# Set-up of a graph layer on eight cores: first loads and products by halves of K, low parts on VectorE

### Which function is being tuned?

```python
Wh = h @ W
e = Wh @ a_src + (Wh @ a_dst).T
...
BCdt = Wh @ W_bcdt + b_bcdt
B, C, dt = jnp.split(BCdt, 3, axis=1)
Asm = jax.nn.softmax(dt + A[None, :], axis=1)
ab = Asm * B @ abp_w + abp_b
hs = Wh * ab
hz = hs @ W_hz + b_hz
h_part, z = jnp.split(hz, 2, axis=1)
hs = (h_part * jax.nn.silu(z) + h_part * D) @ out_w + out_b
c_proj = C @ cp_w + cp_b
hs = hs * (1.0 + c_proj)
```

### What does the change do?

The loads, the high parts and the first products (`project`) go by halves of K and serve both groups before the second half, with two and three filler matmuls between them. All low parts of weights move from GpSimd to VectorE, those of `W_bcdt` in two pieces, `dt` ahead of `b`. The load of `W_hz` goes out one scan chunk earlier. The lists of TensorE, ScalarE and VectorE are reordered: `wd_row`, `constants`, `c_row` and `scores(1)`, `scores(2)` come later, `ab` comes ahead of the low parts of the state, `out_part(0, ...)` is cut at 2 and 3 in place of 1 and 2, and in the attention `g_low(1)` comes behind the last two state blocks.

```diff
@@ -65,12 +65,11 @@
-HIGH_AT = {"W": 1, "W_bcdt": 3, "W_hz": 4}
-LOW_AT = {"W": ("low_v", 2), "W_bcdt": ("low_p", 1), "W_hz": ("low_p", 3)}
-
-
-JOBS = [("wh", 0), ("wd", 0), ("wh", 1), ("wc", 0), ("dt", 0), ("b", 0), ("dt_turn", 0), ("dt", 1), ("b", 1), ("s", 0), ("dt_turn", 1), ("a_turn", 0), ("c", 0),
-        ("abp", 0), ("s", 1), ("a_turn", 1), ("c", 1), ("abp", 1), ("hz0", 0), ("hz1", 0), ("hz2", 0), ("hz3", 0),
+HALVES = {"W": 1, "dt": 3, "b": 4, "W_hz": 5}
+
+
+JOBS = [("wh", 0), ("wh", 1), ("wd", 0), ("dt", 0), ("wc", 0), ("b", 0), ("dt_turn", 0), ("dt", 1), ("b", 1), ("s", 0), ("dt_turn", 1), ("c", 0), ("a_turn", 0),
+        ("s", 1), ("abp", 0), ("a_turn", 1), ("c", 1), ("abp", 1), ("hz0", 0), ("hz1", 0), ("hz2", 0), ("hz3", 0),
...
         for k in range(FK):
             sp.dma_start(raw["W"][:, k], d["W"][k * P:(k + 1) * P, :]).then_inc(sem[f"in_W{k}"], 16)
-            xt(0, (k,))
+            for g in range(GROUPS):
+                xt(g, k)
         sp.dma_start(col[:, :], d["columns"]).then_inc(sem["in_col"], 16)
         sp.dma_start(wt_sb[:, :, :], d["wt"].rearrange("(k p) c -> p k c", p=P)).then_inc(sem["in_wt"], 16)
-        xt(1)
+        weight("W_bcdt")
         sp.dma_start(wct[:, :], d["wct"]).then_inc(sem["in_wct"], 16)
-        weight("W_bcdt")
         sp.dma_start(abp_w[:, :], d["abp_w"]).then_inc(sem["in_abp_w"], 16)
         scan(0)
+        weight("W_hz")
         scan(1)
-        weight("W_hz")
...
-        low("W_bcdt", slice(2 * S, 3 * S))
-        low("W_bcdt", slice(0, S)).then_inc(sem["low_p"], 1)
-        for k in range(FK):
-            pool.wait_ge(sem["weight_hi"], HIGH_AT["W_hz"] + k)
-            nc.gpsimd.tensor_tensor(lo["W_hz"][:, k], raw["W_hz"][:, k], hi["W_hz"][:, k].bitcast(F32), ALU.subtract).then_inc(sem["low_p"], 1)
         keep["x_pad"]()
...
+            fill(WARM)
+
+        def fill(times):
+
+            for _ in range(times):
                 nc.tensor.matmul(ps[:, BANKS - 1, 0:P], ident[:, :], ident[:, :], start=True, stop=True)
 
-        def project(g):
+        def project(g, k):
+            at = k * GROUPS + g + 1
+            pe.wait_ge(sem["weight_hi"], HALVES["W"] + k)
+            pe.wait_ge(sem["xt_hi"], at)
             for b in range(FK):
-                out, cols = bank(pe, "wh", g, b, "wh_lo", g * FK + b + 1), slice(b * P, (b + 1) * P)
-                for k in range(FK):
-                    at = g * FK + k + 1
-                    pe.wait_ge(sem["weight_hi"], HIGH_AT["W"] + k)
-                    pe.wait_ge(sem["xt_hi"], at)
-                    nc.tensor.matmul(out, hi["W"][:, k, cols], xt_hi[:, g, k], start=(k == 0), stop=False)
-                    pe.wait_ge(sem["low_v"], k + 1)
-                    nc.tensor.matmul(out, lo["W"][:, k, cols], xt_hi[:, g, k], start=False, stop=False)
-                    pe.wait_ge(sem["xt_lo"], at)
-                    last = nc.tensor.matmul(out, hi["W"][:, k, cols], xt_lo[:, g, k], start=False, stop=(k == FK - 1))
-                last.then_inc(sem["wh_mm"], 1)
-
-        def from_wh(g, out, n, cols):
-            weight(pe, n)
+                if k == 0:
+                    bank(pe, "wh", g, b, "wh_lo", g * FK + b + 1)
+                out, cols = made("wh", g, b), slice(b * P, (b + 1) * P)
+                nc.tensor.matmul(out, hi["W"][:, k, cols], xt_hi[:, g, k], start=(k == 0), stop=False)
+                pe.wait_ge(sem["weight_lo"], HALVES["W"] + k)
+                nc.tensor.matmul(out, lo["W"][:, k, cols], xt_hi[:, g, k], start=False, stop=False)
+                pe.wait_ge(sem["xt_lo"], at)
+                last = nc.tensor.matmul(out, hi["W"][:, k, cols], xt_lo[:, g, k], start=False, stop=(k == FK - 1))
+                if k == FK - 1:
+                    last.then_inc(sem["wh_mm"], 1)
+
+        def from_wh(g, out, part, cols):
+            pe.wait_ge(sem["weight_lo"], HALVES[part])
...
-        warm_up(), project(0), wd_row(), project(1), constants(), dt(0), b_part(0), dt_turn(0), dt(1), b_part(1), s_row(0), dt_turn(1), a_turn(0), c_row(0)
-        abp(0), s_row(1), a_turn(1), c_row(1), abp(1), hz(0, 0), hz(0, 1), hz(0, 2), hz(0, 3)
-        hz(1, 0), hz(1, 1), hz(1, 2), hz(1, 3), out_part(0, 1), turn_extremes(), out_part(0, 2), spread_extremes(), out_part(0, 4), out_part(1, 4)
+        warm_up(), project(0, 0), fill(2), project(1, 0), fill(3), project(0, 1), project(1, 1), wd_row()
+        dt(0), constants(), b_part(0), dt_turn(0), dt(1), b_part(1), s_row(0), dt_turn(1), c_row(0), a_turn(0), s_row(1), abp(0), a_turn(1), c_row(1), abp(1)
+        hz(0, 0), hz(0, 1), hz(0, 2), hz(0, 3), hz(1, 0), hz(1, 1), hz(1, 2), hz(1, 3)
+        out_part(0, 2), turn_extremes(), out_part(0, 3), spread_extremes(), out_part(0, 4), out_part(1, 4)
...
-        high_part("W", 0), xt_high(0, (0,)), high_part("W", 1), xt_high(0, (1,)), s_high(), xt_high(1), wh_parts(0), wd_copy(), high("W_bcdt"), wh_parts(1)
-        c_high(), dt_copy(0), b_copy(0), softmax(0), dt_copy(1), b_copy(1), softmax(1), high_part("W_hz", 0), s_copy(0), high_part("W_hz", 1)
-        c_copy(0), h0_high(0), s_copy(1), c_copy(1), h0_high(1)
-        z_silu(0, 0), add_D(0, 0), z_silu(0, 1), add_D(0, 1), z_silu(0, 2), add_D(0, 2), z_silu(0, 3), add_D(0, 3)
+        high_W(0), xt_high(0, 0), xt_high(1, 0), high_W(1), xt_high(0, 1), xt_high(1, 1), s_high(), wh_high(0, 0), wh_copy(0, 0), wh_high(0, 1), wh_copy(0, 1)
+        wh_high(1, 0), wh_copy(1, 0), high_bcdt(2 * S), wh_high(1, 1), wh_copy(1, 1), high_bcdt(0), dt_copy(0), c_high(), wd_copy(), softmax(0), dt_copy(1)
+        b_copy(0), high_hz(0), high_hz(1), s_copy(0), softmax(1), b_copy(1), c_copy(0), h0_high(0, 0), h0_high(0, 1), s_copy(1), h0_high(1, 0)
+        z_silu(0, 0), h0_high(1, 1), add_D(0, 0), c_copy(1), z_silu(0, 1), add_D(0, 1), z_silu(0, 2), add_D(0, 2), z_silu(0, 3), add_D(0, 3)
         z_silu(1, 0), add_D(1, 0), z_silu(1, 1), add_D(1, 1), z_silu(1, 2), add_D(1, 2), z_silu(1, 3), add_D(1, 3)
...
+        def low_bcdt(part, at):
+            low(lo["W_bcdt"][:, :, at:at + S], raw["W_bcdt"][:, :, at:at + S], hi["W_bcdt"][:, :, at:at + S], "weight_hi", HALVES[part], "weight_lo")
+
+        def low_hz(k):
+            low(lo["W_hz"][:, k], raw["W_hz"][:, k], hi["W_hz"][:, k], "weight_hi", HALVES["W_hz"] + k, "weight_lo")
...
-        low_W(0), xt_low(0, (0,)), low_W(1), xt_low(0, (1,)), dt_bias(), s_weights(), xt_low(1), wh_low(0), wh_low(1), scores(0), c_weights(), scores(1), maximum(0), scores(2)
-        shares(0), maximum(1), ab(0), shares(1), h0(0), h0_low(0), ab(1), h0(1), h0_low(1), scores(3)
-        scores(4), scores(5), u_product(0, 0), scores(6), u_product(0, 1), scores(7), scores(8), u_product(0, 2), scores(9), scores(10), u_product(0, 3)
-        scores(11), scores(12), u_product(1, 0), scores(13), scores(14), u_product(1, 1), scores(15)
+        low_W(0), xt_low(0, 0), xt_low(1, 0), low_W(1), xt_low(0, 1), xt_low(1, 1), dt_bias(), s_weights(), wh_low(0, 0), wh_low(0, 1), wh_low(1, 0)
+        low_bcdt("dt", 2 * S), wh_low(1, 1), low_bcdt("b", 0), scores(0), c_weights(), maximum(0), scores(1), shares(0), maximum(1), low_hz(0), ab(0)
+        low_hz(1), shares(1), h0(0, 0), h0(0, 1), ab(1), h0_low(0, 0), h0_low(0, 1), h0(1, 0), scores(2), h0(1, 1), h0_low(1, 0), h0_low(1, 1)
+        scores(3), scores(4), scores(5), u_product(0, 0), scores(6), u_product(0, 1), scores(7), scores(8), u_product(0, 2), scores(9), scores(10)
+        u_product(0, 3), scores(11), scores(12), u_product(1, 0), scores(13), scores(14), u_product(1, 1), scores(15)
...
-            weight(0), g_low(0), weight(1), w_low(0), g_low(1), state_0(), state_1()
+            weight(0), g_low(0), weight(1), w_low(0), state_0(), state_1(), g_low(1)
```

More of the change, by code:

```diff
@@ L254, in weight, with xt @@
             sp.dma_start(raw[n], d[n].rearrange("(k p) c -> p k c", p=P)).then_inc(sem["in_" + n], 16)
-        def xt(g, ks=range(FK)):
-            for k in ks:
-                sp.dma_start(xt_raw[:, g, k], d["xt_own"][k, :, g * COLS:(g + 1) * COLS]).then_inc(sem[f"in_xt{g * FK + k}"], 16)
+        def xt(g, k):
+            sp.dma_start(xt_raw[:, g, k], d["xt_own"][k, :, g * COLS:(g + 1) * COLS]).then_inc(sem[f"in_xt{g * FK + k}"], 16)
         def scan(c):
@@ L282, in gpsimd @@
     def gpsimd(pool):
-        def low(n, cols=slice(None)):
-            pool.wait_ge(sem["weight_hi"], HIGH_AT[n])
-            return nc.gpsimd.tensor_tensor(lo[n][:, :, cols], raw[n][:, :, cols], hi[n][:, :, cols].bitcast(F32), ALU.subtract)
         nc.gpsimd.memset(ident[:, :], 0.0).then_inc(sem["consts"], 1)
@@ L300, in tensor @@
         outs, out_made = {}, [0, 0]
-        def weight(pe, n):
-            pe.wait_ge(sem[LOW_AT[n][0]], LOW_AT[n][1])
         def wd_row():
@@ L318, in warm_up @@
             pe.wait_ge(sem["consts"], 3)
-            for _ in range(WARM):
+            fill(WARM)
+        def fill(times):
+            for _ in range(times):
```

(77 more changed lines are left out.)

### Where does the old version spend its time?

The page is one execution under the profiler, slowest core; times in us unless marked ns, Lnnn a source line. Parts: engine busy times, 40 slices in busy tenths (PEclk is TensorE's granted clock), DMA queues, the critical chain, the costliest instruction groups (busy, mean ns, idle before and its releaser), DMA issues.

```text
span 346.1 us, 6392 instructions; the slowest of 8 cores (342.7 to 346.1 us)
## 1 busy us (share of the span) xinstructions
PE 327.8 (95%) x2275; PEld 299.8 (87%) x2275; DVE 300.1 (87%) x550; ACT 226.5 (65%) x410; POOL 24.0 (7%) x36
## 2 busy tenths in 40 slices
PE   5998899999999999999999999999999999999970
PEld 4785588549999999999999999999998888998960
DVE  1486699879999999999988999999957869898986
ACT  3667355465766877787777777877844357959741
POOL 0105000000000000000000000000000130411112
PEclk9699699999999999999999999999999999999995
DMA  6996079985899999999899999996200000000001
GB/s 152 343 339 218 1 216 289 314 282 196 254 242 299 319 293 321 313 318 313 233 315 329 325 319 319 326 313 216 63 4 1 2 2 0 2 0 31 2 30 61
DMA packets 24065, 68.48 MB, mean 198 GB/s; under 512 B 2016, under 2 KB 15072, under 8 KB 18912
## 3 DMA queue, kind: packets, MB, share of 16 engines
q1 hardware_dynamic: 24032, 68.06, 62.5%
HBM read 67.00 MB, written 1.05 MB: 197 GB/s over the span
## 4 chain that ended last, share of the span: by engine, by line
PE 87%; DVE 5%; issue 3%; DMA 2%; ACT 1%; POOL 0%; SPq 0%; DVEq 0%; POOLq 0%
PE ps L782 18%; PE ps L778 17%; PE ps L779 17%; PE ps L1101 3%; PE ps L1100 3%; PE ps L1102 3%; PE ps L130 3%; PE ps L131 3%; PE ps L132 2%; PE ps L1124 2%; PE ps L1123 2%; PE ps L1125 2%; PE ps L1112 2%; DMA early_xt_raw<-xt_own 2%; DVE early_junk L563 2%
## 5 line engine op out<-in xcount | busy, mean ns | idle before, releaser
L778 PE MATMUL ps<-ring_g_hi,ring_w_hi 128*128 128x258 f32 x504 | 124.1, 283 | 0.1
L779 PE MATMUL ps<-ring_g_lo,ring_w_hi 128*128 128x258 f32 x504 | 123.6, 282 | 0.0
L778 PEld LDWEIGHTS ps<-ring_g_hi,ring_w_hi 128*128 128x128 f32 x504 | 95.2, 189 | 0.7 <-DVE hs L599 0.3
L779 PEld LDWEIGHTS ps<-ring_g_lo,ring_w_hi 128*128 128x128 f32 x504 | 95.4, 189 | 0.2 <-issue 0.2
L820 ACT ACTIVATE ring_w_hi<-ring_m 128x1024 fp32r<-128x1024 f32 x64 | 67.7, 1058 | 42.1 <-PE ps L782 26.5
L885 DVE SCALAR_TENSOR_TENSOR ring_m<-he,q_all,ring_adj 128x1024 f32<-128x1024 f32 x64 | 82.3, 1286 | 0.0
L891 DVE SCALAR_TENSOR_TENSOR ring_w_lo<-ring_m,ring_w_hi 128x1024 fp32r<-128x1024 f32 x64 | 78.5, 1226 | 3.9 <-ACT ring_w_hi L820 3.7
L782 PE MATMUL ps<-ring_g_hi,ring_w_lo 128*128 128x258 f32 x504 | 70.8, 283 | 0.0
L782 PEld LDWEIGHTS ps<-ring_g_hi,ring_w_lo 128*128 128x128 f32 x504 | 65.0, 189 | 0.0
L806 ACT ACTIVATE ring_x_in<-ring_x_in,f_all 128x256 f32<-128x256 f32 x64 | 32.0, 500 | 4.7 <-DMA ring_x_in<-x_chunks 4.7
L897 DVE TENSOR_TENSOR ring_g_lo<-ring_x_in,ring_g_hi 128x516 fp32r<-128x516 f32 x32 | 22.3, 696 | 1.0 <-ACT ring_g_hi L814 1.0
(11 more groups left out here) (199 smaller groups left out, 553.8 us busy)
## 6 DMA issues: line engine op xcount, KB each, us to landing
ring_adj<-adj_chunks SPq DMA_DIRECT2D x32, 1024.0 KB, 11.7
early_x_sb<-x_chunks SPq DMA_DIRECT2D x8, 1024.0 KB, 10.1
ring_x_in<-x_chunks SPq DMA_DIRECT2D x32, 256.0 KB, 10.8
ring_xt_slot<-xt_slices SPq DMA_DIRECT2D x16, 512.0 KB, 12.5
early_xt_raw<-xt_own SPq DMA_DIRECT2D x4, 256.0 KB, 6.5
long_W_hz_raw<-W_hz SPq DMA_DIRECT2D x1, 1024.0 KB, 14.4
late_g_w_raw<-g_w SPq DMA_DIRECT2D x1, 1024.0 KB, 13.7
late_fe_w_raw<-fe_w SPq DMA_DIRECT2D x2, 512.0 KB, 10.4
```

Source lines behind the costliest of these rows:

```text
L778: nc.tensor.matmul(ps[:, s, 0:FE], w, g_hi[:, c % GC, k], start=begin, stop=False)
L779: nc.tensor.matmul(ps[:, s, 0:FE], w, g_lo[:, c % GC, k], start=False, stop=False)
```

### How long did it take before?

| | before |
|---|---|
| time, median of 3 runs (range) | 346.16 us (345.89 to 348.48) |
| profiled execution: its own time, span of its slowest core | 348.27 us, 346.1 us |
| spans of the 8 cores | 342.7 to 346.1 us |
| TensorE / VectorE / ScalarE / GpSimd busy | 95% / 87% / 65% / 7% |
| core 3, 0 to 18 us: granted clock of TensorE, its busy time | 0.81, 13.58 us |
| core 3, 33 to 42 us: granted clock, TensorE and VectorE busy | 0.63, 5.89 us and 5.78 us |
| core 3, 42 to 64 us: granted clock, TensorE and VectorE busy | 1.00, 22.00 us and 22.00 us |

### Did it help?

Faster: a run takes 1.3% less time than it did.

The changed kernel took 343.87 us (median of 10 runs, 341.68 to 344.68), the kernel before 347.97 us in the same comparison: ratio 0.9872, 95% interval 0.9848 to 0.9896.

What follows compares the result with a forecast made beforehand. VectorE, with TensorE close behind, was taken to end the set-up. 1.6 us ahead of the scores plus waits of 1.34 and 1.0 us behind give 3.9 us on every core; with 0.6 us of clock, 341.6 us, range 339.3 to 344.6 us.

Steps and rivals of the forecast that it cites:

- GpSimd slows the first low parts of the state by 1.9 us: Set-up: two low parts take 3.40 us beside 1.46 us for the second two, as GpSimd works then; change takes 1.9 us away.
- The first product with `W_bcdt` starts some 2 us sooner: Set-up, TensorE: products by halves let the first product with W_bcdt start some 2 us sooner.
- New work of 3.5 us on VectorE, most of it in waits: Set-up: about 3.5 us of new VectorE work, estimated from 0.7 us for 512 columns, most of it in waits.
- The last low part of the state comes 1.6 us sooner at full clock: End of the state's low parts: 37.1 us in place of 42.1 us, but a core at full clock gains only 1.6 us.
- The wait of VectorE for the first out product, 1.34 us, goes: Behind the scores: VectorE's 1.34 us wait goes on every core, as the first out product is begun earlier.
- The wait of 1.0 us for a high part goes: Behind the scores: VectorE's 1.0 us wait for the high part that the state blocks stood behind goes on every core.
- The slowest core's 3.4 us are a loss of clock, of which 0.6 us come back: Set-up: 3.4 us of the 5.0 us are clock loss only some cores have; 0.6 us counted, since it can fall elsewhere.
- The way to the other side: Low parts queue on VectorE, TensorE idles in the first 35 us, its clock falls on more cores; time 347.5 us.

### Why the prediction held, and where it missed

The forecast was 341.6 us against 346.16 us, 4.6 us less; measured were 343.87 us against 347.97 us, 4.1 us less. The main cause of the gain is one wait that closed in the middle of the set-up. Before, VectorE made two low parts of the state in 3.40 us, slowed by GpSimd, and only then the product with the shares that TensorE needed next; so TensorE idled 3.11 us on every core, and on three of eight its granted clock fell (0.81, 0.63 and 0.81 over 33 to 42 us). The change takes away both halves of this: the slow operation (1.28 us now) and its place in front. With both put back into the changed kernel, and all else kept, the ratio to the kernel before is 1.0018 (0.9983 to 1.0052), the idle time is 3.65 us and the clock falls on all 8 cores. With the slow operation alone put back it is 0.9906 (0.9871 to 0.9940), without a fall of the clock. With the order alone changed in the kernel before it is 0.9956 (0.9929 to 0.9982).

By place, in the profiled executions and as the median over the 8 cores: the last low part of the state ends at 36.6 us instead of 39.5 us, and the first state block starts 27.2 us behind it instead of 28.6 us. So about 3.0 us are gained ahead of the scores and 1.4 us behind them.

Point by point (the typical core is the median span over all cores and runs of a kernel):

- GpSimd slows the first low parts of the state by 1.9 us: right. They fell from 3.40 to 1.28 us, 2.1 us. With GpSimd's work put back where it was the typical core took 341.4 us instead of 339.1 us.
- The first product with `W_bcdt` starts some 2 us sooner: too large. It starts 0.9 us sooner on a core at full clock (15.64 us against 16.55 us). With loads and products by groups again the typical core took 340.3 us, 1.2 us more.
- New work of 3.5 us on VectorE, most of it in waits: the size is right (3.3 us on a core at full clock), and it cost less than was counted. From the first product with `W_bcdt` to the last low part of the state a core at full clock takes 21.1 us instead of 22.1 us, 1.1 us less although the slow operation gave 2.1 us; so new work and new order cost about 1.1 us there. With 2 and 1.9 us on the one side and 1.6 us as the outcome, the forecast had counted 2.3 us.
- The last low part of the state comes 1.6 us sooner at full clock: near, 2.0 us (36.7 us against 38.7 us). In part this is luck, as the two misses above, 1.1 and 1.2 us, cancel.
- The wait of VectorE for the first out product, 1.34 us, goes: right for the change as a whole. But it was priced as free of the rest, and it isn't. With only this reorder of the out products and that of the low part of g put into the kernel before, the ratio was 1.0014 (0.9982 to 1.0046): the extremes then stand behind a longer out product, and VectorE waits 1.61 to 1.74 us for them, instead of 0.36 us, on the four cores whose clock had fallen. About 0.1 us of the gain is left there, and 1.1 us on the other four.
- The wait of 1.0 us for a high part goes, because the low part of g moves behind the state blocks: wrong. VectorE waits 1.05 us for TensorE's out products at that place, where it had waited 1.04 us for ScalarE. From the first mask to the third, VectorE takes 7.19 us before and after. The forecast took a wait off without asking which would end next.
- The slowest core's 3.4 us are a loss of clock, of which 0.6 us come back: the wrong step, in size and in mechanism. The second pair of products with `abp_w` takes 3.75 us on the slowest core and 1.96 us at full clock, so the pair explains 1.8 us of the 3.4. The other 1.6 us were there already at the first product with `W_bcdt` (18.19 us against 16.55 us), behind a late load and a stretch at half clock in the first 14 us. And the forecast took the clock as a loss that some cores have and that may come back elsewhere; it did not tie it to the idle time of 3.11 us, which stands on every core and which the new order removes. In the changed kernel no core's clock fell after 18 us.
- The slowest core still gained no more than the typical one (346.0 to 341.4 us, 4.6 us, and 343.8 to 339.1 us, 4.7 us). In the profiled execution it is now a core that falls behind in the first 11 us: its first high part of x starts at 6.57 us instead of 4.43 us, its first products follow at half speed, and it ends 2.5 us above the typical core. Another core, 1.3 us late with the same high part but at full speed, was only 0.1 us late at its first product with `W_bcdt`, this one 2.4 us.
- The way to the other side, low parts queueing on VectorE so that TensorE idles and its clock falls on more cores, did not happen: TensorE waits 1.25 us for the low part of `W_bcdt` at 15.6 us, as it had waited 1.27 us for GpSimd before.

The total came out near with luck in it: the 1.0 us at the low part of g never came, while the typical core gained 3.0 us ahead of the scores instead of the 1.6 us counted for every core. One reservation: typical cores of different kernels were partly measured on different chips, and the kernel before differs by 0.6 us between two chips. So the 1.2 us of the halves and the 2.3 us of GpSimd's work are good to about half a microsecond; the places in the traces (0.8 us and 2.1 us at the last low part of the state) are firmer. The 1.9 us that moving the product with the shares alone brought in the kernel before are from one chip.

### What carries over to other kernels?

Look for the operation that another engine waits for and put it ahead of work that nobody needs yet; here one swap of two steps was worth 1.9 us on the typical core, even with the slow operation left as it was. Move elementwise work from GpSimd to VectorE if it runs beside VectorE operations with two SBUF inputs and VectorE has waits to take it in: here it took 2.4 us of VectorE's own time, of which 1.9 us had been waits (1.14 and 0.75 us with the work left on GpSimd), while the stop of 2.1 us lay where TensorE was waiting. And when an earlier wait is closed, look at the next place where TensorE gets ahead and idles: there the clock can fall in turn (4 of 8 cores after 1.9 us of idle time). A longer piece of ready work in front of that wait (here more of the out product) shortens the idle time to 1.15 us, and no clock fell; that it was this piece which kept the clock up was not tested by itself. While TensorE is still late the same piece is of little use: it gave 0.1 us instead of 1.1 us.

### What did the runs show of the hardware?

- An elementwise operation of VectorE with both inputs in SBUF, issued while GpSimd works through a 128x1024 subtraction, ended 0.55 us behind GpSimd (two in a row 1.15 us behind it), which is about their usual time; it reads as a stop, not as a lower rate: 2.26 us for an operation of 0.69 us, 3.38 us for two that take 1.28 us. With one input in PSUM it keeps its 0.69 us.
- The length of an idle time alone did not tell whether TensorE's clock falls. An idle time of 3.10 to 3.14 us brought it down on 3 of 8 cores in the kernel before and on 4 of 8 with only the out products and the low part of g reordered; one of 3.63 to 3.66 us, with the slow operation and the old order put back into the changed kernel, on 8 of 8. Ahead of the extremes, one of 1.93 to 1.98 us brought it down on 4 of 8, and one of 1.50 us (the slow operation alone put back) or of 1.14 to 1.16 us (the changed kernel) on none. The Trainium skill, TensorE: Matmul & The Clock Gate, section What's actually happening, tells of a clock set by how busy TensorE has been recently. These counts agree, and no run here shows why one core falls and its neighbour, with the same idle time, does not.
- The granted clock of the records can miss a slow stretch in the first microseconds. On core 2 of the changed kernel the window from 7.4 to 9.0 us reads 1.00, while its products follow each other at 0.43 us. That is the pace of the 1.2 GHz level, seen on core 3 of the kernel before over 10 to 13 us at a granted clock of 0.50. There the time between products is the better witness:

```profile
7.40:9.00 1.60, 1.60 (x4) 1.27 (x5) 1.50 (x3) 0.84 (x3) 0.00 (x0) 1.00 0.96 313
```
